# Chunk products on two row tiles of 64 features, with spread keys of 512 columns

**Profiler page.** One profiled execution on the slowest core, in us unless ns is written; L12 is line 12 of the kernel. 1 busy time (PEld: TensorE's weight loads), 2 busy tenths in 40 slices (PEclk: granted clock), 3 DMA queues, 4 the chain that ended last, 5 costly groups with the idle time before them and its releaser, 6 DMA issues. The chain is left out here.

```text
span 1627.8 us, 58479 instructions
## 1 busy us (share of the span) xinstructions
PE 1144.9 (70%) x20996; PEld 939.4 (58%) x20997; DVE 1050.1 (65%) x2772; ACT 830.9 (51%) x1965; POOL 477.3 (29%) x487
## 2 busy tenths in 40 slices
PE   0079960788888888300888888899999798079970
PEld 0068850677777777200566666676776697058850
DVE  3234434699999999567966987996443465434433
ACT  0045530566666666200667767787886454135530
POOL 2500016133333333411324434445331121600016
PEclk9999985899999999655789999999999799589995
DMA  6752236344444444238488699688775798922226
GB/s 209 248 190 74 74 90 196 104 160 161 161 161 161 161 161 165 79 132 277 135 271 271 187 286 279 175 263 235 205 204 145 228 346 266 283 65 77 77 79 180
DMA packets 213901, 293.80 MB, mean 180 GB/s; under 512 B 39090, under 2 KB 157490, under 8 KB 213042
## 3 DMA queue, kind: packets, MB, share of 16 engines
q1 hardware_dynamic: 183138, 246.05, 48.5%
q10 hardware_dynamic: 24528, 29.92, 5.5%
q0 software_dynamic: 6144, 16.79, 3.4%
HBM read 143.21 MB, written 122.19 MB: 163 GB/s over the span
## 5 line engine op out<-in xcount | busy, mean ns | idle before, releaser
L892 POOL TENSOR_TENSOR a_kbd<-a_kqt,const_mask_sb 128x1024 f32<-128x1024 f32 x64 | 125.7, 1964 | 273.6 <-ACT a_kqt L796 273.6
L1394 POOL TENSOR_TENSOR c_kv<-c_qkv_in,c_rec_in 128x256 f32<-128x256 f32 x128 | 101.5, 813 | 349.5 <-DMA c_rec_in<-records 346.5
L549 POOL DMA_INDIRECT fc_y<-slot_results,pos_gather x64 | 62.8, 982 | 336.8 <-PEq L71 317.9
L1102 PE MATMUL c_ps_s<-c_ybd,c_state 128*16 128x128 f32 x4096 | 136.7, 290 | 30.8 <-issue 18.5
L869 DVE TENSOR_TENSOR a_kbd<-a_kqt,const_mask_sb 128x1024 f32<-128x1024 f32 x64 | 147.8, 2309 | 9.3 <-ACT a_kqt L796 9.3
L1102 PEld LDWEIGHTS c_ps_s<-c_ybd,c_state 128*16 128x16 f32 x4096 | 115.5, 102 | 48.2 <-issue 43.8
L1064 PE MATMUL c_ps_wwt<-c_tbd,c_kv 64*32 64x64 f32 x4096 | 58.5, 234 | 105.6 <-DVE c_tbd L1242 97.3
L394 PE MATMUL fe_psx<-const_ident_sb,fe_xs 128*128 128x128 f32 x160 | 31.8, 282 | 131.1 <-DMA fe_xs<-slot_rows 131.1
L741 PE MATMUL a_ps_g<-a_kbd,a_kqt 128*32 128x128 f32 x2048 | 73.6, 282 | 70.5 <-issue 29.0
L1090 PE MATMUL c_ps_y<-c_kabd,c_wu 64*32 64x128 f32 x4096 | 118.7, 289 | 0.0
L1064 PEld LDWEIGHTS c_ps_wwt<-c_tbd,c_kv 64*32 64x32 f32 x4096 | 47.9, 110 | 121.7 <-issue 121.6
(11 more groups left out here) (146 smaller groups left out, 3002.3 us busy)
## 6 DMA issues: line engine op xcount, KB each, us to landing
c_ybd<-c_y_sb SPq DMA_DIRECT2D x256, 128.0 KB
c_qkv_in<-projections SPq DMA_DIRECT2D x64, 384.0 KB, 3.6
c_rec_in<-records SPq DMA_DIRECT2D x64, 296.0 KB, 4.0
projections<-a_proj SPq DMA_DIRECT2D x64, 256.0 KB, 2.7
projections<-a_tok SPq DMA_DIRECT2D x64, 256.0 KB, 2.1
chunk_products<-a_gram SPq DMA_DIRECT2D x64, 256.0 KB, 2.2
records<-c_record ACTq DMA_DIRECT2D x16, 672.0 KB
fe_xs<-slot_rows SPq DMA_DIRECT2D x80, 128.0 KB, 2.0
```

The costliest lines, as they stand in the source:

```text
L892: pool.tensor_tensor(kbd[:, t.p, 1].rearrange("p h (b t) -> p h b t", b=B), kqt[:, t.p, B:2 * B, 0].unsqueeze(1).broadcast_to([P, HALF, B, ...
L1102: last = pe.matmul(ps_s[m * QUAD:m * QUAD + HD, b], state[:, t.p, b, m], ybd[:, t.p, :, m, b], start=True, stop=True)
L1394: return pool.tensor_tensor(dst, src, factor.unsqueeze(2).broadcast_to([P, H, HD]), ALU.mult)
```

**Starting point.**

| what | value |
| --- | --- |
| time, median of 3 runs | 1630.57 us (1629.38 to 1634.6) |
| the profiled execution's own time | 1629.53 us |
| its span, first to last instruction | 1627.8 us |
| granted TensorE clock over the span, mean share of full speed | 0.890 |
| PE / PEld / DVE busy | 1144.9 / 939.4 / 1050.1 us |
| ACT / POOL busy | 830.9 / 477.3 us |
| spread on VectorE (L869), 64 of them | 147.8 us, mean 2309 ns |
| spread on GpSimd (L892), 64 of them | 125.7 us, mean 1964 ns |
| chunk products (L741), 2048 records | 73.6 us busy, idle before 70.5 us |
| first and last start of the spread on VectorE | 309.1 and 674.2 us |

**Reference program.**

```python
x = x + 0.5 * ffn(layernorm(x), ...)
x = x + attn(layernorm(x), ...)
x = x + 0.5 * ffn(layernorm(x), ...)

# in attn:
q = l2_normalize((x @ Wq).reshape(batch, seq_len, H, hd))
k = l2_normalize((x @ Wk).reshape(batch, seq_len, H, hd))
v = (x @ Wv).reshape(batch, seq_len, H, hd)
alpha, beta = sigmoid(x @ Wa + ba), sigmoid(x @ Wb + bb)
def step(state, inp):
    q_t, k_t, v_t, a_t, b_t = inp
    pred = einsum('bhde,bhd->bhe', state, k_t)
    update = einsum('bhe,bhd->bhde', b_t[..., None] * (v_t - pred), k_t)
    state = a_t[..., None, None] * state + update
    return state, einsum('bhde,bhd->bhe', state, q_t)
```

**Patch.** The features of a half (8 heads) are taken as two row tiles of 64 partitions with 4 heads each. The mask has 4 columns (head of the partition within its row tile), and the keys are spread over 4 x 128 = 512 columns. Each chunk product over 128 partitions and 128 columns becomes two, one for each row tile, over 64 partitions and 64 columns, with results in two banks, one for each row tile, 256 columns of each in use. These two banks were the two turns of the result buffer; now each turn uses both, and a turn's products wait for the eviction of the turn before. The products run with the halves outside and the sequences inside. The eviction puts the blocks of 64 columns back in the order that they had. VectorE's copy of one column of the statistics (`mark`) gives way to an empty instruction, and one such is added on TensorE ahead of the chunk products.

```diff
--- before.py
+++ after.py
@@ -595,6 +595,7 @@
 ATT_COLS = H * C + H
 REC = INV_COLS + ATT_COLS
 ROWS = 2
+HPR = H // 2 // ROWS
 BR = B // ROWS
 HR = P // ROWS
 SC_COLS = 4 * H
@@ -645,18 +646,18 @@
         st, mv = sb("st", [P, 2, 6]), sb("mv", [P, 2, 2])
         sd, rs = sb("sd", [P, 2]), sb("rs", [P, 2])
         x_h, x_l = sb("x_h", [P, KT, P], F32R), sb("x_l", [P, KT, P], F32R)
-        sq, mark = sb("sq", [P, 2 * D]), sb("mark", [P, 1])
+        sq = sb("sq", [P, 2 * D])
         ss, nrm, rn = sb("ss", [P, 2 * H]), sb("nrm", [P, 2 * H]), sb("rn", [P, 2, 2 * H])
         proj = sb("proj", [P, 2, PROJ])
         tok = sb("tok", [P, 2, 2 * D])
         kqt = sb("kqt", [P, 2, 2 * B, 2, C])
-        kbd = sb("kbd", [P, 2, 2, HALF, P])
+        kbd = sb("kbd", [P, 2, 2, HPR, P])
         gram = sb("gram", [P, 2, 2 * D])
         ps_x, ps_p = pb("ps_x", [P, 512]), pb("ps_p", [P, THIRDS, 512])
-        ps_t, ps_g = pb("ps_t", [P, 2, 2, P]), pb("ps_g", [P, 2, 512])
+        ps_t, ps_g = pb("ps_t", [P, 2, 2, P]), pb("ps_g", [P, ROWS, 512])
 
         names = ["p0", "p1", "p2", "c0", "c1", "c2", "vg0", "vg1", "x0", "x1", "mv", "sd", "rs", "cl", "chain", "xn", "xt", "xh", "xl", "sq", "ss", "nrm", "rn", "unit",
-                 "tqk", "kqt", "kbd0", "kbd1", "g", "gev", "tok0", "tok1", "ab0", "ab1", "gst0", "gst1"]
+                 "tqk", "kqt", "kbd0", "kbd1", "begun", "moments_begun", "g", "gev", "tok0", "tok1", "ab0", "ab1", "gst0", "gst1"]
         s = {n: ctx.semaphore("a_" + n) for n in names}
         x_t = x.rearrange("(c t b) d -> c b t d", t=C, b=B)
         tok_t = d["tok"].rearrange("(c p) n -> p c n", p=P)
@@ -734,13 +735,17 @@
                 pe.wait_ge(s["kqt"], t.j + 1)
                 pe.wait_ge(s["kbd0"], t.j + 1)
                 pe.wait_ge(s["kbd1"], t.j + 1)
-                at_least(pe, s["gev"], t.j - 1)
-                for b in range(B):
-                    q, bh = b % NQ, b // NQ
-                    for half in range(2):
-                        last = pe.matmul(ps_g[q * QUAD:(q + 1) * QUAD, t.p, (2 * bh + half) * P:(2 * bh + half + 1) * P],
-                                         kqt[:, t.p, half * B + b].rearrange("p n t -> p (n t)"),
-                                         kbd[:, t.p, half, :, b * C:(b + 1) * C], start=True, stop=True)
+                at_least(pe, s["gev"], t.j)
+                pe.nop().then_inc(s["begun"], 1)
+                for half in range(2):
+                    for b in range(B):
+                        q, bh = b % NQ, b // NQ
+                        for r in range(ROWS):
+                            rows = slice(r * HR, (r + 1) * HR)
+                            cols = slice((2 * bh + half) * HR, (2 * bh + half + 1) * HR)
+                            last = pe.matmul(ps_g[q * QUAD:(q + 1) * QUAD, r, cols],
+                                             kqt[rows, t.p, half * B + b].rearrange("p n t -> p (n t)"),
+                                             kbd[rows, t.p, half, :, b * C:(b + 1) * C], start=True, stop=True)
                 last.then_inc(s["g"], 1)
 
             def iteration(t):
@@ -800,7 +805,8 @@
             def copy_gram(t):
                 act.wait_ge(s["g"], t.j + 1)
                 at_least(act, s[f"gst{t.p}"], t.half * 16)
-                act.activation(gram[:, t.p], ps_g[:, t.p], ACT.Copy).then_inc(s["gev"], 1)
+                act.activation(gram[:, t.p].rearrange("p (a r x) -> p r a x", r=ROWS, x=HR),
+                               ps_g[:, :, 0:2 * P].rearrange("p r (a x) -> p r a x", x=HR), ACT.Copy).then_inc(s["gev"], 1)
 
             def iteration(t):
                 sk.do(norms, t.plus(-1))
@@ -825,7 +831,7 @@
                 at_least(dve, s["xn"], t.j - 1)
                 dve.bn_stats(st[:, t.p], xt[:, t.p]).then_inc(s["chain"], 1)
                 dve.wait_ge(s["chain"], t.j + 1)
-                dve.tensor_copy(mark[:], st[:, t.p, 0:1])
+                dve.nop().then_inc(s["moments_begun"], 1)
                 dve.bn_aggr(mv[:, t.p], st[:, t.p]).then_inc(s["mv"], 1)
 
             def normalise(t):
@@ -867,8 +873,8 @@
                 dve.wait_ge(s["kqt"], t.j + 1)
                 at_least(dve, s["g"], t.j - 1)
                 dve.tensor_tensor(kbd[:, t.p, 0].rearrange("p h (b t) -> p h b t", b=B),
-                                  kqt[:, t.p, 0:B, 0].unsqueeze(1).broadcast_to([P, HALF, B, C]),
-                                  c["mask16"][:].unsqueeze(2).unsqueeze(3).broadcast_to([P, HALF, B, C]), ALU.mult).then_inc(s["kbd0"], 1)
+                                  kqt[:, t.p, 0:B, 0].unsqueeze(1).broadcast_to([P, HPR, B, C]),
+                                  c["mask16"][:].unsqueeze(2).unsqueeze(3).broadcast_to([P, HPR, B, C]), ALU.mult).then_inc(s["kbd0"], 1)
 
             def iteration(t):
                 sk.do(sums, t.plus(-1))
@@ -890,8 +896,8 @@
                 pool.wait_ge(s["kqt"], t.j + 1)
                 at_least(pool, s["g"], t.j - 1)
                 pool.tensor_tensor(kbd[:, t.p, 1].rearrange("p h (b t) -> p h b t", b=B),
-                                   kqt[:, t.p, B:2 * B, 0].unsqueeze(1).broadcast_to([P, HALF, B, C]),
-                                   c["mask16"][:].unsqueeze(2).unsqueeze(3).broadcast_to([P, HALF, B, C]), ALU.mult).then_inc(s["kbd1"], 1)
+                                   kqt[:, t.p, B:2 * B, 0].unsqueeze(1).broadcast_to([P, HPR, B, C]),
+                                   c["mask16"][:].unsqueeze(2).unsqueeze(3).broadcast_to([P, HPR, B, C]), ALU.mult).then_inc(s["kbd1"], 1)
 
             sk.run(lambda t: sk.do(spread1, t.plus(-2)), -1, 6, TILES + 3)
 
@@ -1608,7 +1614,7 @@
     "eps": ([P, 1], lambda: np.full((P, 1), EPS)),
     "minus_half": ([P, 2], lambda: np.full((P, 2), -0.5)),
     "mask_b": ([P, BR], lambda: np.arange(P)[:, None] // C % BR == np.arange(BR)[None]),
-    "mask16": ([P, HALF], lambda: np.arange(P)[:, None] // HD == np.arange(HALF)[None]),
+    "mask16": ([P, HPR], lambda: np.arange(P)[:, None] % HR // HD == np.arange(HPR)[None]),
 }
```

**After the run.** The edit saved 4.4% of the run time.

The changed kernel takes 1559.24 us (median of 6, 1554.17 to 1563.37) against 1631.46 us for the kernel before on the same chips. The ratio is 0.9558, 95% interval 0.9538 to 0.9579: 72 us less. The profiled execution, the shortest of the six, took 1554.17 us; its span is 1552.4 us.

What follows compares the result with a forecast made beforehand. VectorE bounds the projection turns now, TensorE after the change: 4.84 us unwaited, about 4.65 with shorter products, 4.9 with 0.25 for waits. Saving 0.95 us in 60 turns, some 57 us, gives 1574 us, between 1558 and 1594.

Steps and rivals of the forecast that it cites:

- VectorE bounds, TensorE waits for it: In the 64 projection turns VectorE is busy 47.29 of 50 us; TensorE waits 1.04 us for its spread before the chunk products.
- GpSimd's spread holds VectorE's up: In a projection turn VectorE's 1024-column spread takes 2.47 us, shortest 1.226, ending 1.08 us after GpSimd's, which seems to delay it.
- The spreads of 512 columns: Key spreads in a projection turn: 0.95 us on GpSimd, 0.7 to 0.9 on VectorE; VectorE gives back about 1.6 us.
- The dropped copy gives back a little: On VectorE in a projection turn, dropping the one-column copy saves a little beyond the spread's 1.6 us; turn about 4.2 us.
- TensorE then needs 4.84 us: TensorE's projection turn without the 1.04 us wait; chunk products then take 0.91 us against 1.12, making about 4.65 us.
- 0.25 us more for new waits among the engines: Allowance in each projection turn for waits among ScalarE, VectorE and TensorE that the shorter turn brings, giving 4.9 us.
- The eviction one turn earlier costs nothing: In the projection turns, the new wait for the eviction one turn earlier was claimed to cost nothing.
- The other side: Twice as many chunk products, paced by issue, take about 2.1 us instead of 0.91; with single-turn results the kernel takes 1636 us.

**Why the prediction was right, with too small a gain a turn.**

The main cause: VectorE bounded the 64 turns of the projection, and the longest thing in its turn was the spread of the keys, 2.349 us (median) for 1024 columns, of which about half was standing still behind GpSimd's spread. With 512 columns on both engines it takes 0.693 us. The kernel before with both spreads cut to 512 columns and its old products kept took 1561.93 us, against 1629.49 us for the kernel before, measured beside it, and 1559.24 for the whole change. The new products with the old spreads took 1621.59 us.

- **VectorE bounds, TensorE waits for it.** Right. Before, VectorE was busy in 47.29 of 50 us and TensorE in 42.03; after, TensorE in 49.92 and VectorE in 42.03. TensorE's wait for the spread is gone but for the stage's last three turns. The prediction put VectorE's own turn at about 4.2 us; its busy time came to 3.90 us a turn (42.03 of 50 us, in turns of 4.64).
- **GpSimd's spread holds VectorE's up.** Right, and the largest part. With GpSimd's alone back at 1024 columns, VectorE's spread of 512 columns went from 0.693 to 1.359 us and the kernel to 1589.58 us. With VectorE's alone back at 1024 it took 1.226 us (median), since GpSimd's was over or all but over when it began, and the kernel took 1575.13 us. Either half of the cut alone leaves 16 to 30 us behind. The Trainium skill, page "SBUF — State Buffer", section "SBUF: two separate sides", says that VectorE, for an instruction with two SBUF inputs, and GpSimd hold an exclusive lock on a shared port pair for a whole instruction. The trace agrees: whether it began 0.5 or 1.2 us after GpSimd's, the held spread ended 1.07 to 1.09 us (1024 columns) or 0.54 to 0.56 us (512) after it, in 58 turns of the kernel before and in 56 with GpSimd's alone wide. Nor is it always VectorE that is held. In the last four turns of the stage before the change VectorE began first, took its shortest 1.23 us, and GpSimd's took 2.94 us in place of 1.90:

```profile
655.00 1.23 DVE L869 TENSOR_TENSOR a_kbd<-a_kqt,const_mask_sb 128x1024 f32<-128x1024 f32 x1 [0.33 <-ACT a_kqt L796]
655.05 2.94 POOL L892 TENSOR_TENSOR a_kbd<-a_kqt,const_mask_sb 128x1024 f32<-128x1024 f32 x1 [3.66 <-ACT a_kqt L796]
```

- **The spreads of 512 columns: 0.95 us on GpSimd, 0.7 to 0.9 us on VectorE.** GpSimd took 1.04, VectorE 0.693. The 0.7 to 0.9 was 0.61 us of its own work, half of the shortest spread before, and a rest of the hold-up. Its own work is longer, 0.69 us, and the rest nearly vanished: in a turn of the changed kernel GpSimd's spread ran from 484.00 to 485.04 us, and VectorE's began at 485.01. The narrower work does not only last half as long, it also ends about when the other one begins.
- **The dropped copy gives back a little.** Wrong, and without weight. Before, the aggregation of the statistics began 0.52 us after the statistics (504.97 to 505.49 us), with the copy between them; after, 0.59 us (484.30 to 484.89), with an empty instruction and an idle 0.16 us in its place.
- **TensorE then needs 4.84 us (5.88 less the wait of 1.04) and 0.21 less for the shorter products, about 4.65.** The total meets the measured turn of 4.64 us, but in part by luck, for its parts are off. With narrow spreads and the old products a turn takes 4.76 us. The wait of 1.04 us counts from the end that the profile shows for the transposes of the next tile (506.82 us and 0.38 us long) to the products at 508.24; where nothing waits, in the kernel with narrow spreads and old products, these start 0.31 us after the start of those transposes (483.49 to 483.80 us). So the wait cost 1.11 us, not 1.04:

```profile
506.82 0.38 PE L708 MATMUL a_ps_x<-const_ident_sb,a_xn 128*128 128x128 f32 x2
508.24 1.12 PE L741 MATMUL a_ps_g<-a_kbd,a_kqt 128*32 128x128 f32 x32 [1.04 <-DVE a_kbd L869]
```
```profile
483.49 0.38 PE L710 MATMUL a_ps_x<-const_ident_sb,a_xn 128*128 128x128 f32 x2
483.80 1.12 PE L743 MATMUL a_ps_g<-a_kbd,a_kqt 128*32 128x128 f32 x32
```

  The products went from 1.05 us (from their start to that of the next transposes) to 0.79, a saving of 0.26. That makes 4.50 us, and where nothing waits a turn does take 4.49 (from 425.65 to 430.14 us). But other turns take 4.74 (420.91 to 425.65); on average they lose 0.15 us, as much as the sum had too much in its parts.
- **0.25 us more for new waits among the engines.** This is the step that was mis-sized. Over the 4.65 us of the prediction the turn lost nothing, and over the 4.49 us of a turn without waits it lost 0.15. Predicted were 4.9 us and 57 us saved in 60 turns; measured are 4.64 us and 72 us. The time of 1559 us lies at the low edge of the range of 1558 to 1594.
- **The eviction one turn earlier costs nothing.** The results now fill both banks in every turn, so a turn's products wait for ScalarE's eviction of the turn before. That this is free holds: between 310 and 590 us, 60 turns, TensorE idled 0.5 us in all before the matmuls of the chunk products (last column), and no wait for the eviction shows.

```profile
L746 PE MATMUL a_ps_g<-a_kbd,a_kqt 64*32 64x64 f32 x3870 | 54.2, 224 | 0.5
```

- **The other side: twice as many products, paced by issue, take 2.1 us and the kernel 1636 us.** It did not come: they take 0.79 us where nothing stops them.

Two turns of the changed kernel on TensorE, a longer and a shorter one (timeline: start us, us; the last line is cut off by the end of the window):

```profile
420.91 0.86 PE L746 MATMUL a_ps_g<-a_kbd,a_kqt 64*32 64x64 f32 x64
421.70 0.66 PE L731 MATMUL a_ps_t<-const_ident_sb,a_tok 128*128 128x128 f32 x4
422.26 0.58 PE L720 MATMUL a_ps_p<-a_w_h,a_x_h 128*128 128x352 f32 x2
...
425.65 0.85 PE L746 MATMUL a_ps_g<-a_kbd,a_kqt 64*32 64x64 f32 x64
426.43 0.66 PE L731 MATMUL a_ps_t<-const_ident_sb,a_tok 128*128 128x128 f32 x4
426.84 0.57 PE L720 MATMUL a_ps_p<-a_w_h,a_x_h 128*128 128x352 f32 x2
...
430.14 0.45 PE L746 MATMUL a_ps_g<-a_kbd,a_kqt 64*32 64x64 f32 x32
```

In this longer turn 0.56 us pass from the start of the transposes of keys and queries to the first projection product (421.70 to 422.26 us), in the shorter one 0.41 (426.43 to 426.84). A wait for the low part of the next tile, which VectorE computes, is not the reason: with the new products and both spreads at 1024 columns the same step takes 0.55 to 0.61 us in every other turn. In one of these the low part is done at 487.30 us, 0.63 us ahead of the product:

```profile
486.88 0.42 DVE L874 TENSOR_TENSOR a_x_l<-a_ps_x,a_x_h 128x256 fp32r<-128x256 f32 x1
...
487.33 0.66 PE L732 MATMUL a_ps_t<-const_ident_sb,a_tok 128*128 128x128 f32 x4
...
487.93 0.58 PE L721 MATMUL a_ps_p<-a_w_h,a_x_h 128*128 128x352 f32 x2
```

The step is long at the same 25 places in all four kernels with the new products, and 0.41 to 0.42 us there in the two with the old ones. For these turns TensorE's program is a loop of 26 passes with two turns each, and it goes back to its start 25 times, just between these transposes and these products. So the delay, 0.17 us on average, falls on the loop's way back, and only where the loop holds twice as many products; an estimate from 25 times 0.17 us is 4 us of the stage. Why it does so is not shown. Other turns lose time inside the chunk products (1.08 us from 485.99 us, against 0.85), and that stays open too.

**What to carry to other kernels.**

An instruction's duration on VectorE can hold a wait for GpSimd that no row calls a wait. Compare its median with its minimum and with the end of GpSimd's instruction, and if they overlap, count the saved columns on both engines: here halving both took 1.66 us off VectorE's spread (2.349 to 0.693 us), of which its own fewer columns account for 0.53 us (1.226 to 0.693). And when the bounding engine is freed, take the next engine's turn without its waits as the new turn, and read that turn from one start to the next where nothing waits: on TensorE durations and idle times taken from the rows gave 4.65 us where 4.49 was due. The blanket allowance for new waits, 0.25 us on top of that, made the forecast too small; 0.15 on 4.49 would have met it.

**What the runs showed of the hardware.**

The hold-up is whole and not shared, and it goes against whichever starts second. When GpSimd's two-input instruction on f32 in SBUF is running, VectorE's shows as begun in the profile but seems to do none of its columns: 1024 columns took 1.07 to 1.09 us from GpSimd's end in 58 turns of the kernel before and 1.226 us when nothing held them; 512 columns took 0.54 to 0.56 us from it and 0.66 to 0.69 otherwise. From these numbers only some 0.15 us of VectorE's own time can pass while GpSimd still runs (an estimate: 1.226 less 1.08, 0.69 less 0.54). With GpSimd's spread alone back at 1024 columns the duration shown for VectorE's 512 reached 1.83 us (from 490.79 us) for work of 0.69.

This couples engines that share no data. With shorter products on TensorE GpSimd's spread starts at an earlier point of VectorE's turn, and VectorE's spread of the same width fell from a mean of 2.37 to 2.01 us, 0.36 us, while the turn fell by 0.30. That is most likely how a kernel bound by VectorE came to gain 18.6 us in the stage (8 us of the kernel's time) from a change on TensorE; the smaller edits that came with it were not run apart.
